# Two strips as a unit, with narrow variances, roots and softmax divisors spread through DRAM

### Which function is being tuned?

```python
# x: (32, 56, 56, 128)
x = depthwise_conv3x3(x, kernel, centre tap 0) + x
y = ln(x) * norm1_w + norm1_b                      # over the 128 channels
y = roll(y, (-3, -3)); win = 7x7 windows of y      # 64 windows an image, N = 49
q, k, v = win @ qkv_w.T                            # 8 heads of 16
attn = softmax(q k^T * scale + bias + mask)        # 49 x 49 for each head
x = x + unroll((attn v) @ proj_w.T + proj_b)
z = ln(x) * norm2_w + norm2_b
return x + gelu(z @ fc1_w.T + fc1_b) @ fc2_w.T + fc2_b   # 128 -> 512 -> 128
```

### What was edited?

Every engine's list now covers a pair of strips, with new orders and deeper buffers. The centring matrix is multiplied into the weights of q, k, v and fc1 once at the start, so the normalisations multiply the uncentred rows and move from VectorE to GpSimd; the centring products remain for the squares. The variance product is cut into four products of 32 columns by 98 tokens, placed side by side, so log and root are 98 wide; the roots go to DRAM and come back spread over the partitions (strips 0, 1 and 31 keep the old form). The exponentials go undivided to the transposes and the value product; reciprocals are transposed on VectorE, spread through DRAM in the same way, and VectorE multiplies by them after the value product, where ScalarE copied before. One table load of each kind now serves a pair. The input comes once, in rows of 58, and the last tap is written in two pieces of columns.

```diff
-IN, X0S, VS, SOFTS, X1S, GELUS = 3, 4, 4, 2, 2, 1
+IN = 3
+X0S = 6
+X1S = 4
+GELUS = 2
+DIRECT = (0, 1, 31)
...
+            def put_1(n):
+                if n in DIRECT:
+                    return
+                sp.wait_ge(root1_ready, n + 1)
+                sp.dma_start(rows_1[n % ROWS_D].rearrange("(j t) -> j t", j=4), root1[0:C:32, n % SQS, :]).then_inc(root1_stored[n % ROWS_D], 16)
+            def get_1(n):
...
+                spread(sp, root1_stored, n)
+                sp.dma_start(rstd1[:, n % RSTDS, :], bass.AP(tensor=rows_1.tensor, offset=n % ROWS_D * TOK, ap=[[0, C], [1, TOK]])).then_inc(rstd1_in[n % RSTDS], 16)
+            def put_d(n):
+                sp.wait_ge(inv_turned, n + 1)
...
+            def get_d(n):
+                landed(sp, inv_stored, n)
...
-            def probabilities_0(n):
...
+            def normalise_1(n):
+                spread(pool, rstd1_in, n)
...
+                pool.tensor_tensor(by_window(y[:, n % YS, :]), windows(strip_x0(n)), windows(rstd1[:, n % RSTDS, :]), ALU.mult).then_inc(y_ready, 1)
...
+            def normalise_2(n):
...
+                pool.tensor_tensor(z[:, n % ZS, :], x1[:, n % X1S, :], rstd2[:, n % RSTDS, :], ALU.mult).then_inc(z_ready, 1)
...
             def log_1(n):
                 act.wait_ge(var1_mm, n + 1)
-                act.activation(lnv1[:], ps("variance_1"), ACT.Ln, bias=eps[:]).then_inc(lnv1_ready, 1)
+                width = TOK if n in DIRECT else CHUNK
+                act.activation(lnv1[:, n % SQS, 0:width], bank("variance_1", n)[:, 0:width], ACT.Ln, bias=eps[:]).then_inc(lnv1_ready, 1)
...
+                    for c0, c1, dc in ((0, SIDE - SHIFT, SHIFT), (SIDE - SHIFT, SIDE, SHIFT - SIDE)):
+                        ins = dve.scalar_tensor_tensor(out=rolled[:, r0:r1, c0:c1],
...
-            def normalise_1(n):
-                dve.wait_ge(rstd1_ready, n + 1)
-                dve.tensor_tensor(by_window(y[:]), windows(ps("centre_1")), windows(rstd1[:]), ALU.mult).then_inc(y_ready, 1)
...
+            def inv_t(n):
+                dve.wait_ge(den_ready, n + 1)
+                dve.transpose(inv_across[:, n % INVS, :], inv_den[:, n % INVS, :]).then_inc(inv_turned, 1)
+
+            def attention(n):
+                landed(dve, inv_in, n)
+                dve.wait_ge(pv_mm, n + 1)
+                dve.tensor_tensor(windows(attn[:, n % ATTNS, :]), by_window(ps("prob_by_v", n)),
...
             def variance_1(n):
...
+                    for j in range(4):
+                        ins = pe.matmul(bank("variance_1", n)[32 * j:32 * j + 32, 0:CHUNK], mean_w[:, 0:32],
+                                        sq1[:, n % SQS, j * CHUNK:(j + 1) * CHUNK], start=True, stop=True, tile_position=(0, 32 * j))
+                    ins.then_inc(var1_mm, 1)
```

More of the change, by code:

```diff
@@ L24 @@
 FIRST_EDGE = 2
-WARMERS, SPARE, IDLE_BANK = 16, 7, 6
+WARMERS, IDLE_BANK = 16, 6
+WIDE = SIDE + 2
+CHUNK = TOK // 4
 GROUPS = C // 32
@@ L35 @@
 HALO_ROWS = SIDE + 4
-IN, X0S, VS, SOFTS, X1S, GELUS = 3, 4, 4, 2, 2, 1
-TAPS = [(dy, dx) for dy in range(3) for dx in range(3) if (dy, dx) != (1, 1)]
-BANK = {"centre_1": 4, "variance_1": 1, "product_q": 2, "product_k": 0, "product_v": 5, "transposes_0": 6,
-        "transposes_1": 4, "prob_by_v": 0, "projection": 6, "centre_2": 3, "variance_2": 7, "fc1_0": 6,
-        "fc1_1": 4, "fc1_2": 7, "fc1_3": 7, "fc2": 5}
+IN = 3
+X0S = 6
+VS = 4
+SOFTS = 2
+X1S = 4
+GELUS = 2
+ACCS = 3
+SQS = 2
+RSTDS = 2
+YS = 3
+QS = 2
+PROBS = 2
+INVS = 2
+ATTNS = 2
+ZS = 3
+OUTS = 4
+ROWS_D = 2
+PTS = 1
+DIRECT = (0, 1, 31)
+LATE = 7
+TAPS = [(dy, dx) for dy in range(3) for dx in range(3) if (dy, dx) != (1, 1)]
+BANK = {"centre_1": (4, 6,), "variance_1": (3, 0,), "product_v": (5, 0,), "product_q": (0, 1,),
[4 rows of a table added]
 COLUMNS = (("taps", 9), ("proj_b", 1), ("norm1_w", 1), ("norm1_b", 1), ("norm2_w", 1), ("norm2_b", 1),
@@ L51, with build @@
 N_PAIRS = N_SCALARS + CPB_HID + REL * REL
-def build(nc, x, columns, pairs, qkv_centre, win_mask, late, rel_rows, out):
+def build(nc, x, columns, pairs, qkv_centre, win_mask, late, rel_rows, rows_1, rows_2, rows_d, out):
     with ExitStack() as ctx:
@@ L104, in build @@
         table = sb("table", [C, 2, GROUPS, PAIRS * 2 * N])
-        x_in = sb("x_in", [C, IN, 3, max(ROWS) * SIDE])
-        acc = sb("acc", [C, 2, (WS + 2) * SIDE])
+        x_in = sb("x_in", [C, IN, max(ROWS) * WIDE])
+        acc = sb("acc", [C, ACCS, (WS + 2) * SIDE])
         x0 = sb("x0", [C, X0S, TOK])
[L110 to L116, removed]
+        sq1 = sb("sq1", [C, SQS, TOK])
+        lnv1 = sb("lnv1", [C, SQS, TOK])
+        root1 = sb("root1", [C, SQS, CHUNK])
+        rstd1 = sb("rstd1", [C, RSTDS, TOK])
+        y = sb("y", [C, YS, TOK])
+        y_r = sb("y_r", [C, YS, 2, TOK], F32R)
+        q = sb("q", [C, QS, TOK + 64 - N])
+        k = sb("k", [C, QS, PER, 2, N])
         v = sb("v", [C, VS, PER, C])
@@ L119, in build, with bank, ps, two_banks @@
         neg_max = sb("neg_max", [C, GROUPS * PAIRS * 2])
+        prob = sb("prob", [C, PROBS, GROUPS * PAIRS * 2, 64])
         den = sb("den", [C, GROUPS * PAIRS * 2])
[L121 to L124, removed]
-        x1 = sb("x1", [C, X1S, TOK])
[L126 to L132, removed]
+        inv_den = sb("inv_den", [C, INVS, GROUPS * PAIRS * 2])
+        inv_across = sb("inv_across", [C, INVS, 32])
+        inv_wide = sb("inv_wide", [C, INVS, PAIRS, C])
+        prob_t = sb("prob_t", [C, PTS, GROUPS, PAIRS, 2, N])
+        attn = sb("attn", [C, ATTNS, TOK])
+        x1 = sb("x1", [C, X1S, TOK])
+        sq2 = sb("sq2", [C, SQS, TOK])
+        lnv2 = sb("lnv2", [C, SQS, TOK])
+        root2 = sb("root2", [C, SQS, CHUNK])
+        rstd2 = sb("rstd2", [C, RSTDS, TOK])
+        z = sb("z", [C, ZS, TOK])
+        z_r = sb("z_r", [C, ZS, 2, TOK], F32R)
+        gelu = sb("gelu", [C, GELUS, HB, TOK])
+        y_out = sb("y_out", [C, OUTS, TOK])
         ps_all = ctx.enter_context(nc.psum_tensor("ps_all", [C, 8, 512], F32))
         ps_s = ps_all[:, 0:GROUPS, :]
[L138 to L145, removed]
+        def bank(name, n):
+            return ps_all[:, BANK[name][n % len(BANK[name])], :]
+        def ps(name, n):
+            return bank(name, n)[:, 0:TOK]
+        def two_banks(name, n):
+            b = BANK[name][n % len(BANK[name])]
+            return ps_all[:, b:b + 2, :]
+        def four_banks(n):
+            b = BANK["scores"][n % len(BANK["scores"])]
+            return ps_all[:, b:b + GROUPS, :]
         pairs_in = sem("pairs_in")
@@ L172, in build @@
         wqk_lo = sem("wqk_lo")
+        wqk_ready = sem("wqk_ready")
+        wfc1_ready = sem("wfc1_ready")
+        folded = sem("folded")
         v_weights = sem("v_weights")
@@ L188, in build @@
[L188 to L207, removed]
+        y_stored = [sem(f"y_stored{n}") for n in range(OUTS)]
+        root1_stored = [sem(f"root1_stored{n}") for n in range(ROWS_D)]
+        root2_stored = [sem(f"root2_stored{n}") for n in range(ROWS_D)]
@@ new lines, in build @@
+        inv_stored = [sem(f"inv_stored{n}") for n in range(ROWS_D)]
+        rstd1_in = [sem(f"rstd1_in{n}") for n in range(RSTDS)]
+        rstd2_in = [sem(f"rstd2_in{n}") for n in range(RSTDS)]
+        inv_in = [sem(f"inv_in{n}") for n in range(INVS)]
+        tap_done = [sem(f"tap_done{n}") for n in range(7)]
+        conv_done = sem("conv_done")
+        xc1_mm = sem("xc1_mm")
+        sq1_ready = sem("sq1_ready")
+        var1_mm = sem("var1_mm")
+        lnv1_ready = sem("lnv1_ready")
+        root1_ready = sem("root1_ready")
@@ L210, in build @@
+        y_ready = sem("y_ready")
         y_hi = sem("y_hi")
         y_lo = sem("y_lo")
+        v_mm = sem("v_mm")
+        v_even_ready = sem("v_even_ready")
+        v_odd_ready = sem("v_odd_ready")
+        q_mm = sem("q_mm")
+        q_ready = sem("q_ready")
+        k_mm = sem("k_mm")
+        k_odd_ready = sem("k_odd_ready")
+        s_mm = sem("s_mm")
+        biased = sem("biased")
+        max_ready = [sem(f"max_ready{n}") for n in range(2)]
+        shifted = [sem(f"shifted{n}") for n in range(2)]
@@ new lines, in build @@
+        exp_ready = [sem(f"exp_ready{n}") for n in range(2)]
+        den_sum = [sem(f"den_sum{n}") for n in range(2)]
+        den_ready = sem("den_ready")
+        pt_mm = [sem(f"pt_mm{n}") for n in range(4)]
+        pt_ready = [sem(f"pt_ready{n}") for n in range(2)]
+        pv_mm = sem("pv_mm")
+        inv_turned = sem("inv_turned")
+        attn_ready = sem("attn_ready")
+        proj_mm = sem("proj_mm")
+        x1_ready = sem("x1_ready")
+        xc2_mm = sem("xc2_mm")
+        sq2_ready = sem("sq2_ready")
@@ L212, in build @@
+        var2_mm = sem("var2_mm")
+        lnv2_ready = sem("lnv2_ready")
+        root2_ready = sem("root2_ready")
+        z_ready = sem("z_ready")
         z_hi = sem("z_hi")
         z_lo = sem("z_lo")
[L216 to L223, removed]
@@ L224, in build @@
-        proj_mm = sem("proj_mm")
```

(225 more changed lines are left out.)

517 lines of the change are left out of this document (230 added, 287 removed), and 4 rows, old and new, of the table BANK.

### Where does the old version spend its time?

How to read it: one execution, slowest core, us unless ns; L and a number is a source line. 1 busy time by engine, 2 the same in 40 slices (tenths; PEclk the granted TensorE clock), 3 DMA queues, 4 the chain that set the end, 5 groups by cost and what they waited for, 6 DMA issues and landing times.

```text
span 507.4 us, 15827 instructions; the slowest of 8 cores (504.9 to 507.4 us)
## 1 busy us (share of the span) xinstructions
PE 480.9 (95%) x6888; PEld 356.9 (70%) x6888; DVE 462.5 (91%) x679; ACT 457.0 (90%) x750; POOL 312.2 (62%) x208
## 2 busy tenths in 40 slices
PE   6967899999999999999999999999999999999886
PEld 6655677777777777777777777777777777777653
DVE  6899999999999999999999999999999999986621
ACT  3425999999999999999999999999999999999974
POOL 4136677767766676667666676667666676665530
PEclk9695999999999999999999999999999999999999
DMA  7350121222211221222211221222211220000000
GB/s 177 108 187 5 60 93 62 79 79 80 77 44 55 79 92 63 80 79 78 79 34 62 81 93 62 78 79 79 73 33 70 80 92 1 19 19 18 17 17 33
DMA packets 18692, 34.21 MB, mean 67 GB/s; under 512 B 1803, under 2 KB 16830, under 8 KB 18622
## 3 DMA queue, kind: packets, MB, share of 16 engines
q1 hardware_dynamic: 18622, 33.19, 19.8%
HBM read 26.68 MB, written 6.43 MB: 65 GB/s over the span
## 4 chain that ended last, share of the span: by engine, by line
PE 59%; DVE 16%; ACT 14%; POOL 4%; issue 4%; DMA 1%; SPq 0%; POOLq 0%; ACTq 0%; DVEq 0%
PE ps_all L924 5%; ACT L539 5%; PE ps_all L972 5%; PE ps_all L978 4%; DVE acc L661 4%; PE ps_all L890 4%; ACT prob_t L490 3%; PE ps_all L903 3%; PE ps_all L899 3%; PE ps_all L1026 3%; PE ps_all L982 3%; PE ps_all L986 3%; PE ps_all L1037 3%; ACT prob_t L484 3%; PE ps_all L1030 3%
## 5 line engine op out<-in xcount | busy, mean ns | idle before, releaser
L661 DVE SCALAR_TENSOR_TENSOR acc<-x_in,columns_sb,acc 128x392 f32<-128x392 f32 (+1 forms) x192 | 134.7, 702 | 1.5
L361 POOL TENSOR_TENSOR prob<-soft,inv_den 128x784 f32<-128x784 f32 x32 | 56.6, 1770 | 75.8 <-DVE inv_den L745 75.8
L345 POOL TENSOR_TENSOR y_r<-y,y_r 128x392 fp32r<-128x392 f32 x32 | 33.5, 1047 | 75.3 <-ACT y_r L447 75.3
L890 PEld LDWEIGHTS ps_all<-late_sb,prob 113*128 113x128 f32 x512 | 53.5, 143 | 19.9 <-issue 6.7
L890 PE MATMUL ps_all<-late_sb,prob 113*128 113x113 f32 x512 | 63.4, 268 | 3.1 <-POOL prob L366 1.8
L366 POOL TENSOR_TENSOR prob<-soft,inv_den 128x784 f32<-128x784 f32 x32 | 55.4, 1731 | 13.8 <-DVE inv_den L755 13.8
L349 POOL TENSOR_TENSOR soft<-soft,neg_max 128x784 f32<-128x784 f32 x32 | 57.9, 1810 | 4.0 <-DVE neg_max L729 4.0
L724 DVE TENSOR_TENSOR soft<-ps_all,table 128x1568 f32<-128x1568 f32 x32 | 57.3, 1790 | 1.9 <-PE ps_all L880 1.8
L354 POOL TENSOR_TENSOR soft<-soft,neg_max 128x784 f32<-128x784 f32 x32 | 57.9, 1808 | 0.0
L371 POOL TENSOR_TENSOR z_r<-z,z_r 128x392 fp32r<-128x392 f32 x32 | 42.4, 1324 | 10.6 <-ACT z_r L512 10.6
L542 ACT ACT_TABLE_LOAD x32 | 41.1, 1283 | 0.6
(11 more groups left out here) (147 smaller groups left out, 1324.6 us busy)
## 6 DMA issues: line engine op xcount, KB each, us to landing
x_in<-in_x SPq DMA_DIRECT2D x28, 756.0 KB, 5.4
out_y<-y_out SPq DMA_DIRECT2D x32, 196.0 KB, 1.9
x_in<-in_x SPq DMA_DIRECT2D x4, 924.0 KB, 6.0
late_sb<-in_late SPq DMA_DIRECT2D x1, 640.0 KB, 5.0
qkv_centre_sb<-in_qkv_centre SPq DMA_DIRECT2D x1, 256.0 KB, 7.6
wmask<-in_win_mask SPq DMA_DIRECT2D x1, 196.0 KB, 11.6
bias_q<-rel_rows SPq DMA_DIRECT2D x7, 10.7 KB
bias_q<-bias_q SPq DMA_DIRECT2D x1, 75.0 KB
```

The costliest lines, as they stand in the source:

```text
L361: pool.tensor_tensor(prob[:, n % 2, 0 * ROWS_H:1 * ROWS_H, 0:N], half_of_soft(n, 0), per_row(inv_den, 0), ALU.mult).then_inc(prob_ready[0], 1)
L661: return dve.scalar_tensor_tensor(out=sums, in0=src(dy, dx), scalar=scale, in1=sums, op0=ALU.mult, op1=ALU.add)
L890: ins = pe.transpose(to[:, p * 128:p * 128 + QUERIES], prob[0:QUERIES, n % 2, m:m + 2, :].rearrange("q e k -> q (e k)"), ident[0:QUERIES, ...
```

### How fast was the old version?

| what | value |
|---|---|
| median time | 508.81 us |
| profiled execution, span of its slowest core | 507.4 us |
| PE busy | 480.9 us (95%) |
| VectorE busy | 462.5 us (91%) |
| ScalarE busy | 457.0 us (90%) |
| GpSimd busy | 312.2 us (62%) |
| chain that ended last | PE 59%, DVE 16%, ACT 14%, POOL 4% |
| two table loads a strip (L539, L542) | 1.283 us each |
| division on GpSimd, two halves a strip (L361, L366) | 1.77 and 1.73 us |
| low part of y and of z on GpSimd (L345, L371) | 1.05 and 1.32 us |
| input of one strip | 756 KB, in three shifted copies |

### What was predicted before the run?

PE (TensorE), VectorE and ScalarE, each over 98% busy, bounded the 14.26 us strip; afterwards VectorE would, at about 13.85 us. From 508.8 us, minus 13 for the strips, plus 6 for the end, minus 3: about 499 us, range 484 to 513.

### Did it help?

The kernel now needs 6.2% more time.

The changed kernel takes 540.91 us (median of 4 runs, 537.29 to 542.92), against 508.97 us before (median of 4 runs); the ratio of the runs is 1.0618, with a 95% interval of 1.0588 to 1.0648. It is slower by 32 us. The profiled execution spans 537.5 us on its slowest core; the cores now differ by 11.5 us (526.0 to 537.5), where before they lay within 2.5 us.

The account below looks back on a forecast made before the run.

Parts of the forecast that it names:

- TensorE gains 0.9 us a strip; ScalarE over 2 us; GpSimd gives up work.: Per strip: narrower variance products; one 1.28 us table load, a copy and instruction width gone; 3.5 us division for two 1.1 us products.
- VectorE loses 0.4 us of work a strip and then sets the pace at 13.85 us.: Two normalisations and a reciprocal go; division, small transpose and split last tap come; over 32 strips 13 us gained.
- the sum: The forecast's total for the whole kernel: 508.8 - 13 + 6 - 3, about 499 us.
- The round trips through DRAM: Six a pair in one in-order queue come late; VectorE stands 0.5 us a strip in the division.
- the rival: Late DRAM trips or slower strided taps, with the longer end: about 515 us; slower had a chance of 0.22.
- slower strided taps: VectorE's taps on strided rows each cost 0.05 us more; the alternative to late DRAM trips.
- The longer end costs 6 us, and the beginning and fewer waits give back 3.: About two more strips under way after the last tap cost 6 us; beginning and fewer same-engine waits gain 3 us.
- VectorE's idle quarter behind the last tap: In the kernel before, after the last tap, PE and ScalarE work on alone while VectorE idles a quarter of the time.

### Why was the prediction wrong?

The forecast was 499 us (484 to 513), 10 us faster; the kernel takes 540.9, 32 us slower. **The main cause is that the change emptied TensorE, ScalarE and GpSimd but not VectorE, moved the pace from TensorE to VectorE's list, and let two things stand in that list which cost 39 us: taps that stand still while GpSimd works, and the divisors' trip through DRAM.** With GpSimd's instructions cut to an eighth the changed kernel took 515.4 us, without the divisors' trip 526.8, and with both cuts 501.8, 1.4% faster than the kernel before, and 1% faster than the kernel before with the same GpSimd cut (507.0).

- *TensorE gains 0.9 us a strip; ScalarE over 2 us; GpSimd gives up work.* Right in kind, and a little less than said. Four narrow products side by side held the chain for 0.17 to 0.31 us instead of 0.66, and TensorE's busy time a strip in the middle fell from 14.2 us to 13.4 in the run with both cuts; ScalarE's fell from 14.0 us a strip to 12.0 (457 to 396 us in all), GpSimd's from 312 to 262 in all.
- *VectorE loses 0.4 us of work a strip and then sets the pace at 13.85 us.* This is the step that failed. The parts were sized rightly: division 0.56 us, transpose 0.20, split tap 0.21 more, two reciprocals of 0.245 replaced by one of 0.353. But the plain taps were put at no change, as if their mean held in any order. A tap that starts while GpSimd works waits for it to end; in the kernel before 82 taps a core took 0.98 us, after about 74 took 1.14 where the rest take 0.61. In all, the stretched taps cost VectorE 34 us before and 47 after, and these 13 us are as much as the whole gain that the forecast gave VectorE (0.4 us a strip), so its busy time stayed at 462 us. Without the stretching it would have gone from 428 to 415 us, an estimate from these figures. And setting the pace means that nothing in VectorE's list is hidden any longer: the same cut of GpSimd's work gave the kernel before, whose pace was TensorE's, 2 us, and the changed kernel 25. The run with both cuts took 27.53 us a pair, 13.8 a strip, with TensorE full: the period that the sum had forecast came only with these losses away, and then TensorE, not VectorE, set it.
- *The round trips through DRAM* were named as the way to a slower kernel, with 0.5 us a strip, and left out of the sum. Half a microsecond a strip is 16 us in 32 strips, and that was nearly their size: 14 us came back when the divisors' trip was left out. They belonged in the sum: the multiplication by the divisors stands in VectorE's list behind 6.9 us of transfers, and though VectorE has other work in most of that time, it waited for them for 8 to 13 us a core, and for earlier stores of the output in the same queue for another 4 to 12. The other part of the rival, slower strided taps, is not there: a tap alone takes 0.617 us in rows of 58 and 0.618 in rows of 56. And a fifth output buffer, which took away VectorE's wait for an earlier store, gained nothing that shows (539.3 us), as the wait for the divisors took its place.
- *The longer end costs 6 us, and the beginning and fewer waits give back 3.* The end was sized too high: from the last full pair on it is 2.6 us longer. (VectorE's idle quarter behind the last tap was read from a stretch that starts at 440 us and still holds taps, up to 450; from there to 470 it idled 7 of 20 us.) The beginning went the other way, and this is a second step that failed: VectorE adds the table to the third strip's scores 8 us later, 68.7 us instead of 60.4, and at 68 to 70 us in every variant of the changed kernel. Why is open, as no run changed the beginning or took the pair as the unit away by itself.

The terms, from the run with both cuts: 501.8, 14 for the divisors, 25 for GpSimd, gives 540.8. The 14 and the 25 rest on one execution each, and the changed kernel's four lie 5.6 us apart; the medians by core say nearly the same: 532.6 us, 521.2 without the trip, 510.1 with short GpSimd instructions, 497.5 with both, so 11, 22 and 35. What isn't settled is how the 25 us divide. The cut shortens GpSimd's results' way as well as the taps' waits. That VectorE's busy time fell by 32 us, and that GpSimd was 1% of the chain, speaks for the taps, but no run took away the one without the other. With all variances and roots direct and GpSimd's instructions whole, these fell on about 85 taps instead of 74, and VectorE idled less but was busy for 483 us instead of 462; the kernel took 548.9 us, 8 more.

### What carries over to other kernels?

Busy time can be slack too: 27 us of VectorE's could go in the kernel before for a gain of 2 us. A change that relieves the other engines spends that slack, so ask of every wait in an engine's list, and of every stretched instruction, what it would cost if this engine set the pace. The price of a VectorE instruction with two SBUF operands depends on what GpSimd does at that moment: look at its shortest and longest duration, not its mean, and count the collisions again after any new order. Put a trip through DRAM only where the engine that needs its result has other work in its list for the whole of the trip, some 7 us here; on the slowest core VectorE waited for the divisors in 7 of 32 strips, and that cost it 9 us.

### What did the runs show of the hardware?

- A tap that starts while GpSimd works and outlasts its instruction mostly ends 0.42 to 0.43 us after it (64 of 73 on the slowest core), whichever of the six it is, while a tap alone takes 0.53 to 0.62 us. Part of the tap's own time must then pass while it waits. The means of GpSimd's instructions move with the order too: the low part of y took 1.05 us before and 1.26 after, the low part of z 1.32 and 1.08.
- VectorE instructions with one operand in PSUM (second residual 0.62 us, division 0.56), and reductions (0.96), have the same duration with GpSimd working as without.
- Four products of 32 columns and 98 tokens in four column groups passed in 0.17 to 0.31 us in the chain, against 0.66 for one of 392.
- Rows with a stride cost a tap nothing: the median is 0.617 us in rows of 58 and 0.618 in rows of 56.
